# Filler products of TensorE around the first scan gate and in the pooling stage of an eight-core image kernel: fewer, and without waits of their own

## The edit

Four products and the wait for `n1_0_0` ahead of the first gate are taken out (`WARM_LN1` is 0). Ahead of the last group sums there are 8 products for 11; between these and `w1` there are five without the wait for `gn_rstd3` that stood ahead of the fifth; behind `w2` there are four for five, without the waits for `sc`.

```diff
--- before.py
+++ after.py
@@ -22,8 +22,8 @@
 HP, WP = H + 2, W + 2
 LOWEST = -3.0e38
 
-WARM_START, WARM_GN1 = 12, 8
-WARM_GN2, WARM_G2, WARM_ROWS, WARM_GN3 = 16, 8, 12, 11
+WARM_START, WARM_GN1, WARM_LN1 = 12, 8, 0
+WARM_GN2, WARM_G2, WARM_ROWS, WARM_GN3, WARM_GAP, WARM_SCORE = 16, 8, 12, 8, 5, 4
 WARM_X1 = 3
 EXP_LN_TABLE, SILU_TABLE, SOFTPLUS_TABLE = 6, 18, 24
 COLS = ["q_b", "v_b", "ds_b", "kv_ln_w", "kv_ln_b", "pb0", "ln_g", "ln_b", "fc2_b", "skip",
@@ -1498,8 +1498,7 @@
             for cc in range(CC):
                 mm = e.matmul(s[:, 0:C], mat("mean256"), WP1[:, cc, :], start=(cc == 0), stop=(cc == CC - 1))
             mm.then_inc(*pe_s.step("wpc"))
-            e.wait_ge(*dve_c.at("n1_0_0"))
-            busy(4, 3)
+            busy(WARM_LN1, 3)
             gate(0)
             convolve_low(0)
             convolve(0, 0)
@@ -1673,9 +1672,7 @@
 
             busy(WARM_GN3, 3)
             group_sums(3, pe_l, dve_l)
-            busy(4, 3)
-            e.wait_ge(*act_l.at("gn_rstd3"))
-            busy(1, 3)
+            busy(WARM_GAP, 3)
             s = take("w1", act_l.at("hm3"))
             e.wait_ge(*act_l.at("gn_rstd3"))
             e.wait_ge(*dve_l.at("w1g"))
@@ -1685,11 +1682,7 @@
             s = take("w2", act_l.at("sc"))
             e.wait_ge(*act_l.at("hm3"))
             e.matmul(s[:, 0:1], S16[:, C:C + P], HM3[:, :], start=True, stop=True).then_inc(*pe_l.step("w2"))
-            busy(2, 3)
-            e.wait_ge(*act_l.at("sc"))
-            busy(2, 3)
-            e.wait_ge(*act_l.at("sc"))
-            busy(1, 3)
+            busy(WARM_SCORE, 3)
             for half in range(2):
                 take(f"acc_{half}", dve_l.at(f"o{half}"))
             for k in range(1, KPOOL):
```

## The computation

```python
x = x + L0(gn(x))   # attention, 8 heads, keys and values from a 2x2 downsampled image
x = x + L1(gn(x))   # per 64 channels: gate, 3x3 convolution, state-space scan
x = x + L2(gn(x))   # attention over channels
x = x + L3(gn(x))   # max pools of 7 sizes, two of them mixed by a learned score
# L1, the part that the change touches
xn = layernorm(x, ln_g, ln_b)
z = silu(in_proj_z @ xn)                      # the gate
u = silu(depthwise_conv3x3(in_proj_x @ xn) + cb)
delta = softplus(dt_proj @ (x_proj[:8] @ u) + dt_b)
h[t] = exp(delta[t] * A) * h[t-1] + delta[t] * u[t] * B[t]
# L3
gap = mean(x); s = relu(w2 @ relu(w1 @ gap + b1) + b2)
q = clip(floor(s), 0, 5)                      # pools of size 1, 3, ..., 13
out = (s - q) * pool[q + 1] + (q + 1 - s) * pool[q] + x
```

## Baseline

| what | value |
|---|---|
| device time, median of 3 (lowest to highest) | 209.0 us (208.7 to 210.02) |
| the profiled execution: its time, its span on the slowest core | 209.66 us, 207.9 us |
| spans of the eight cores | 205.4 to 207.9 us |
| mean granted TensorE clock of the cores | 0.983 to 0.989 |
| TensorE busy | 193.8 us (93%) |
| VectorE busy | 130.4 us (63%) |
| ScalarE busy | 113.3 us (55%) |
| the 109 products of `busy` (L1223), within TensorE's time | 27.8 us, 399 ns each |

### Profiler output for the unedited kernel

One profiled execution on the slowest core, in us unless ns is written; L12 is line 12 of the kernel. 1 busy time (PEld: TensorE's weight loads), 2 busy tenths in 40 slices (PEclk: granted clock), 3 DMA queues, 4 the chain that ended last, 5 costly groups with the idle time before them and its releaser, 6 DMA issues.

```text
span 207.9 us, 2760 instructions; the slowest of 8 cores (205.4 to 207.9 us)
## 1 busy us (share of the span) xinstructions
PE 193.8 (93%) x998; PEld 93.2 (45%) x998; DVE 130.4 (63%) x253; ACT 113.3 (55%) x219; POOL 35.1 (17%) x28
## 2 busy tenths in 40 slices
PE   7989999989899999999999999999998988998991
PEld 2469565553323235445443532232435675644340
DVE  2541546969674434679951769866667725578994
ACT  2112446668588834459889694764950702055900
POOL 4000059895700300000000000003700000000000
PEclk9999899969999999999999999999999999999998
DMA  6999232150016000000000000000000000000002
GB/s 131 285 303 297 73 84 68 40 118 2 2 21 233 3 0 0 0 3 0 0 0 3 0 0 0 0 0 2 3 2 0 0 0 3 0 0 3 0 0 101
DMA packets 4186, 9.25 MB, mean 45 GB/s; under 512 B 909, under 2 KB 2189, under 8 KB 3790
## 3 DMA queue, kind: packets, MB, share of 16 engines
q1 hardware_dynamic: 3918, 8.56, 14.3%
q0 software_dynamic: 256, 0.52, 1.0%
HBM read 6.96 MB, written 0.52 MB: 36 GB/s over the span
## 4 chain that ended last, share of the span: by engine, by line
PE 71%; DVE 13%; DMA 6%; ACT 4%; issue 2%; SPq 1%; POOL 1%; DVEq 0%
PE PSB L1241 10%; PE PSB L1494 5%; DMA WDS<-in_wds 4%; PE PSB L1485 4%; PE PSB L1383 4%; PE PSB L1320 4%; PE PSB L1532 3%; PE PSB L1670 3%; PE PSB L1372 3%; PE PSB L1261 3%; DVE BIG L1166 3%; PE PSB L1608 3%; PE PSB L1272 2%; DVE BIG L1173 2%; PE PSB L1399 2%; PE PSB L1223 2%
## 5 line engine op out<-in xcount | busy, mean ns | idle before, releaser
L1223 PE MATMUL PSB<-WARM 128*128 128x512 f16 x109 | 27.8, 399 | 2.8 <-DVE EPS L734 1.5
L823 DVE TENSOR_REDUCE NEGMAX<-PSB 128x2 f32<-128x512 f32 x32 | 20.1, 679 | 3.6 <-PE PSB L1357 3.6
L428 ACT ACTIVATE BIG<-PSB 128x512 f32<-128x512 f32 x32 | 17.3, 600 | 5.9 <-PE PSB L1372 5.6
L1223 PEld LDWEIGHTS PSB<-WARM 128*128 128x128 f16 x109 | 10.7, 105 | 17.2 <-issue 4.2
L723 POOL MEMSET BIG<- 128x5780 f32 x1 | 4.9, 4915 | 71.6 <-PE PSB L1543 71.6
L1357 PE MATMUL PSB<-KST,QST 96*128 96x256 f16 x64 | 12.2, 282 | 1.9 <-DVE NEGMAX L823 1.2
L1372 PE MATMUL PSB<-QST,KST 98*128 98x512 f16 x32 | 11.8, 396 | 0.6 <-ACT BIG L428 0.4
L1699 PE MATMUL PSB<-BIG,WDS 128*128 128x512 f32 x22 | 9.7, 596 | 0.5 <-ACT OFF L644 0.5
L1357 PEld LDWEIGHTS PSB<-KST,QST 96*128 96x128 f16 x64 | 5.4, 99 | 10.3 <-DVE NEGMAX L823 6.3
L352 ACT ACT_TABLE_LOAD x7 | 9.0, 1283 | 0.8 <-PEq L1780 0.7
L505 ACT ACTIVATE BIG<-PSB,SQUARE 64x512 f32<-64x512 f32 x8 | 7.3, 912 | 3.1 <-PE PSB L1485 3.0
(11 more groups left out here) (258 smaller groups left out, 376.5 us busy)
## 6 DMA issues: line engine op xcount, KB each, us to landing
WIDE<-in_wide SPq DMA_DIRECT2D x1, 1280.0 KB, 5.8
BIG<-in_cw SPq DMA_DIRECT2D x1, 1152.0 KB, 12.8
X<-in_x SPq DMA_DIRECT2D x4, 256.0 KB, 5.5
WDS<-in_wds SPq DMA_DIRECT2D x1, 1024.0 KB, 9.3
QST<-QH SPq DMA_DIRECT2D x16, 64.0 KB, 2.1
SQUARE<-in_square SPq DMA_DIRECT2D x1, 556.5 KB
WKV<-in_wkv SPq DMA_DIRECT2D x1, 512.0 KB, 11.3
QST<-QL POOLq DMA_DIRECT2D x8, 64.0 KB, 2.3
```

Source lines behind the costliest of these rows:

```text
L428: e.activation(PROB[:, 8 * u + n, :], bank(f"st{u}_{n}")[:, :], ACT.Exp).then_inc(*act_a.step(f"p{u}_{n}"))
L823: e.tensor_reduce(NEGMAX[:, u, 2 * n:2 * n + 2], bank(f"s{u}_{n}")[:, :].rearrange("p (t k) -> p t k", t=2), AX.X, ALU.max, negate=True).t ...
L1223: e.matmul(PSB[k][:, :], WARM[:, 0:P], WARM[:, :], start=True, stop=True)
```

## Expected

TensorE was taken to bound the kernel around the first gate, VectorE the end of the pooling stage. The gains 0.86 + 0.17 = 1.03 us off 209.0 us gave 208.0 us, range 207.1 to 209.1 us.

## Timing with the edit

The kernel now needs 0.58% less time.

The changed kernel takes 208.22 us, the kernel before 209.2 us, medians of 12 runs each. The ratio of the mean times is 0.9942, with a 95% interval of 0.9918 to 0.9967: faster by 1.2 us of 209.2 (0.7 to 1.7), within 1% as forecast. The profiled execution took 208.25 us and spans 206.4 us on its slowest core, core 7, which was also the slowest before.

What follows compares the result with a forecast made beforehand.

Steps and rivals of the forecast that it cites:

- The gate's part: Ahead of the first gate: without four fillers of 0.215 us each, everything behind moves forward by the whole 0.86 us.
- No loss of clock at the gate: Around the first gate: TensorE stays dense, real products replacing fillers, so no loss of clock is expected.
- The pooling stage: Three fewer fillers free TensorE 0.65 us earlier, but VectorE's maxima bound the end, so only 0.17 us can be won.
- The earlier start of the accumulation: Pooling stage: score and first accumulation may come 0.3 to 0.4 us earlier, as no filler follows the last wait; moves no end.
- The way to the other side: Pooling stage: clock drops to 1.2 GHz, accumulation 4.9 us longer, slack hides about 1, kernel 211.9 us; slower by over 1%: 0.06.
- The likeliest case: Whole kernel: 208.0 us, with no loss of clock counted; chance of within 1% 0.87.
- The sum of 1.03 us: Whole kernel: 0.86 us at the first gate plus 0.17 us in the pooling stage, off 209.0 us.

## Review

### Why the prediction was right

The main cause of the measured 1.2 us is the four filler products ahead of the first gate. In the trace before, TensorE went from the folded weight through these products to the gate without a gap, and the gate's inputs were ready. Taken out alone they shortened the stretch from VectorE's read of the second block's group sums to the gate from 13.88 to 13.02 us on every core and made the kernel 0.5% faster (ratio 0.995, 0.9918 to 0.9981); doubled, they lengthened it to 14.75 us. That is 0.216 us for each, against the 0.215 us that was forecast.

- **The gate's part, forecast 0.86 us off and passed on whole.** The traces of the changed kernel show 0.86 us on all cores, and the stretch behind the gate grew on none. ScalarE's copy, the last of the inputs that the convolution starts with and so the first that could have caught the gain, ended 0.85 us ahead of the convolution's start (96.93 and 97.78 us).
- **No loss of clock at the gate.** The granted clock was 1.00 from 60 to 140 us on all cores before and after: real products took the place of the fillers.
- **The pooling stage, forecast 0.17 us for 0.65 us of filler time.** As a mean of eight cores it is 0.18 us (92.10 to 91.92 us from the gate to VectorE's read of the last group sums). VectorE's maxima are the bound: with no filler left ahead of the sums the read came no sooner (91.94 us). This holds at full clock only. Where the clock was 0.81, the eleven fillers of before took 3.06 us for 2.54, VectorE waited 0.71 us for the sums behind them, and the pooling edit alone made the kernel 0.3% faster (ratio 0.997, 0.995 to 0.999).
- **The earlier start of the accumulation, forecast 0.3 to 0.4 us.** Against the last read it came 0.1 to 0.3 us earlier (4.19 us behind it before, 4.07 on core 7 and 3.92 on core 6 after). It moved no end, as forecast. The reason given for it, that no filler follows the last wait, was off: the filler that had held the score up stood ahead of its first small product (`w1`), which began 1.50 us behind the read before and 1.22 us after. Behind the score's last filler TensorE sat idle in both kernels, 0.48 and 0.84 us, and waited for ScalarE. On core 7, before and then after:

```profile
190.78 0.39 PE L1223 MATMUL PSB<-WARM 128*128 128x512 f16 x1 [0.33 <-ACT GR L361]
191.10 0.25 PE L1683 MATMUL PSB<-GR,W1G 128*16 128x1 f32 x4
```

```profile
188.99 0.24 PE L1680 MATMUL PSB<-GR,W1G 128*16 128x1 f32 x4 [0.16 <-ACT GR L361]
```

- **The way to the other side, a fall of the clock in the pooling stage.** It came true on two of eight cores, but small. The clock fell to 1.2 GHz when the accumulation had begun, and that took 11.41 us for 9.72: 1.7 us more, where the forecast had let it grow by 4.9, for the clock was back at full speed from 196 us on, and not after half of the accumulation's work. VectorE ended 0.90 us later on core 7 and 0.75 us later on core 3, so slack hid 0.8 to 0.9 us, close to the 1 us that was forecast. The store behind it was 0.48 us shorter on core 7 than before, but it varies by as much among the cores without a fall, so the net cost lies between 0.4 and 0.9 us there. The likeliest case had been counted with no fall at all. That the time still lay inside the range is in part luck: a fall left out of the sum was in turn short.

The sum of 1.03 us lies inside the measured 0.7 to 1.7 us. The profiled executions differ by 1.4 us on core 7, and 0.74 us of that lies in the first 84 us, ahead of both edits, with another pattern of the granted clock. It is no evidence for the change, and reading the two spans alone would have put the gain too high.

What stays open: whether the clock falls in the pooling stage because there are fewer fillers or because they no longer wait for steps. Neither was tried alone. The traces suggest, on few cores, that the fall comes with the pooling edit: with the fillers of before, none of the 32 cores in four traces has it, whatever was done at the gate (10 of them at full clock, 22 at 0.81). With those of the change three of 24 have it: two of eight in the changed kernel, none of eight and one of eight in two traces of the pooling edit alone. With none, all eight cores fall. Open too is how much of the measured 1.2 us is owed to the clock of the first 84 us: only one execution of each of the two kernels has a trace. The two parts that are shown, 0.86 and 0.18 us, leave 0.2 us for it and for the falls, less than the interval is wide.

On core 7, 4 us with 1.38 and 1.20 us busy in each half, and no single gap longer than 0.84 us, stand ahead of a granted clock of 0.60 and 0.55. The Trainium skill, page "TensorE: Matmul & The Clock Gate", section "A second HAM failure mode: psum-queue depth-cycling", tells of a kernel whose frequent short idle times between groups of matmuls made the clock swing between its two levels. The trace of core 7 agrees, and on core 0 the same gaps had no such effect.

### What to carry to other kernels

A filler product that keeps TensorE's clock up is free only where TensorE would have idled: ahead of ready work, with no gap behind it on the chain of waits, each one costs its full 0.216 us. Cut fillers there first; in a stage that another engine bounds, cutting them wins little (0.18 us for three here) and puts the clock of the work behind them at risk. Check such a stage on every core, and at a lower clock as well: where the clock was 0.81, the same fillers had become a wait of 0.7 us.

### What the runs showed of the hardware

The clock fell at the same place on some cores and not on others, with the same instructions and nearly the same gaps. In the two stretches of 2 us behind the last group sums TensorE was busy 1.38 and 1.20 us on core 7, where it fell, 1.38 and 1.32 us on core 3, where it fell too, and 1.38 and 1.22 us on core 0, where it did not. Cores 2, 4, 5 and 6 were busy exactly as core 3 and kept the clock. Before the change core 7 was busy 1.38 and 1.53 us there, and kept it too.

A lower clock in the pooling stage cost less than the slower products: on core 7 the accumulation grew by 1.69 us and VectorE ended 0.90 us later, since slack hid the rest. What the split store hides of these 0.90 us is 0.5 us at most.

On two occasions the granted clock was 0.81 from about 165 us to the end on most cores. The Trainium skill, page "TensorE: Matmul & The Clock Gate", section "Seeing it yourself", tells of a limiter that takes a whole die to 13/16 (81.2%) of the clock. The level agrees with the trace, the reach does not: with the pooling stage alone changed, cores 6 and 7 were at 1.00 from 160 us to the end of their work while cores 4 and 5 of the same die were at 0.81, and in the trace before, cores 4 and 5 were at 0.81 and 0.82 from 151 to 154 us while cores 6 and 7 were at 1.00.
